# A graph layer on one core: row statistics piece by piece, and work moved into the waits of the tail

**Profiler page.** How to read it: one execution, slowest core, us unless ns; L and a number is a source line. 1 busy time by engine, 2 the same in 40 slices (tenths; PEclk the granted TensorE clock), 3 DMA queues, 4 the chain that set the end, 5 groups by cost and what they waited for, 6 DMA issues and landing times.

```text
span 2100.6 us, 20784 instructions
## 1 busy us (share of the span) xinstructions
PE 1162.9 (55%) x7010; PEld 1061.4 (51%) x7010; DVE 987.2 (47%) x1722; ACT 933.3 (44%) x1106; POOL 1530.3 (73%) x1628
## 2 busy tenths in 40 slices
PE   4555555555555555555555555555555555555546
PEld 3555445554455545555455545555445555455544
DVE  6454444444444444444444444444444444444444
ACT  3544444444444444444444444444444444444433
POOL 3777777777777777777777777777777777777770
PEclk9666666666666666666666666666666666666666
DMA  8544444444444444444444444444444444444421
GB/s 235 147 109 105 105 105 105 105 112 115 113 105 105 105 105 105 106 107 114 115 109 105 105 105 105 105 105 109 116 114 107 105 105 105 105 105 105 114 61 38
DMA packets 101987, 228.42 MB, mean 109 GB/s; under 512 B 45184, under 2 KB 65460, under 8 KB 91636
## 3 DMA queue, kind: packets, MB, share of 16 engines
q1 hardware_dynamic: 47588, 120.63, 23.1%
q0 software_dynamic: 51584, 105.75, 20.1%
q10 hardware_dynamic: 2704, 0.66, 0.1%
HBM read 218.91 MB, written 8.00 MB: 108 GB/s over the span
## 4 chain that ended last, share of the span: by engine, by line
POOL 69%; issue 23%; DMA 2%; PE 2%; DVE 2%; ACT 1%; SPq 0%; POOLq 0%; DVEq 0%; ACTq 0%
POOL p_rows L396 69%; DMA p_rows<-p_tab,src_all 1%; PE bank L575 1%; DMA q_tab<-s 1%; PE bank L624 0%; PE bank L718 0%; DMA dst_b<-dst_row 0%; DVE bank L897 0%; PE bank L728 0%; DMA x_sb<-x 0%; ACT ref L497 0%; PE bank L660 0%; PE bank L568 0%; ACT s L516 0%; ACT comb L484 0%
## 5 line engine op out<-in xcount | busy, mean ns | idle before, releaser
L396 POOL DMA_INDIRECT p_rows<-p_tab,src_all x1612 | 1523.2, 945 | 522.1 <-issue 488.8
L613 PE MATMUL bank<-q_win,comb 128*128 128x128 f32 x3224 | 626.3, 363 | 433.1 <-ACT s L516 427.0
L613 PEld LDWEIGHTS bank<-q_win,comb 128*128 128x128 f32 x3224 | 558.2, 265 | 473.6 <-issue 407.3
L897 DVE TENSOR_TENSOR bank<-bank,p_rows 128x512 f32<-128x512 f32 x403 | 281.8, 699 | 982.4 <-DMA p_rows<-p_tab,src_all 974.7
L516 ACT ACTIVATE s<-bank 128x512 f32<-128x512 f32 x403 | 240.4, 597 | 1020.5 <-DVE bank L897 1019.5
L624 PE MATMUL bank<-hot,v 128*65 128x96 f32 x3224 | 450.9, 327 | 394.0 <-DVE v L891 393.7
L624 PEld LDWEIGHTS bank<-hot,v 128*65 128x65 f32 x3224 | 435.6, 202 | 415.6 <-DVE v L891 415.2
L484 ACT ACTIVATE comb<-dst_b,row_of 96x1024 f32<-96x1024 int32 (+1 forms) x162 | 217.5, 1343 | 24.2 <-DMA dst_b<-dst_row 24.1
L490 ACT ACTIVATE comb<-comb,ones 96x1024 f32<-96x1024 f32 (+1 forms) x162 | 218.8, 1351 | 2.7
L861 DVE TENSOR_TENSOR hot<-bank,rel 128x960 f32<-128x960 f32 x162 | 184.8, 1142 | 0.0
L884 DVE TENSOR_TENSOR prod<-s,bank 128x512 f32<-128x512 f32 (+2 forms) x163 | 131.7, 808 | 70.6 <-ACT s L516 70.6
(11 more groups left out here) (107 smaller groups left out, 289.8 us busy)
## 6 DMA issues: line engine op xcount, KB each, us to landing
dst_b<-dst_row SPq DMA_DIRECT2D x80, 960.0 KB, 6.6
p_rows<-p_tab,src_all POOLq DMA_INDIRECT x1612, 2.6
comb<-efT SPq DMA_DIRECT2D x80, 320.0 KB
q_win<-q_tab SPq DMA_DIRECT2D x81, 48.0 KB
p_tab<-s SPq DMA_DIRECT2D x12, 256.0 KB, 2.6
q_tab<-s SPq DMA_DIRECT2D x12, 256.0 KB, 5.9
out<-s SPq DMA_DIRECT2D x6, 256.0 KB, 2.3
x_sb<-x SPq DMA_DIRECT2D x2, 512.0 KB, 5.5
```

The costliest lines, as they stand in the source:

```text
L396: pool.indirect_dma_start(p_rows[:, a, t * H2:(t + 1) * H2], None, p_tab, bass.IndirectOffsetOnAxis(src_all[:, g * TG + t:g * TG + t + 1], ...
L613: last = nc.tensor.matmul(ps_z[q][:, (t % TQ) * H2:(t % TQ + 1) * H2], comb[:, a, t * P:(t + 1) * P], q_win[:, a, :], start=True, stop=True)
L897: nc.vector.tensor_tensor(ps_z[q][:], ps_z[q][:], p_rows[:, a, q * 512:(q + 1) * 512], ALU.add).then_inc(z_ok, 1)
```

**Old kernel.**

- time, median of 3 runs: 2107.59 us (2107.26 to 2109.02)
- the profiled execution: time, span: 2102.3 us, 2100.6 us
- busy: GpSimd, TensorE, VectorE, ScalarE: 73%, 55%, 47%, 44%
- chain that ended last: GpSimd gathers, issue, DMA: 69%, 23%, 2%
- first gather issued: 38.90 us after the span's start
- last gather issued: 2052.10 us

**Computes.**

```python
h = jnp.maximum(_layernorm(x, axis=-1), 0.0)          # x: 6250 nodes x 64
# 206250 edges, sorted by receiver (dst): 64 + 64 + 32 features into two 64-wide branches
msg_in = concatenate([h[src], h[dst], edge_attr_32], axis=-1)
messages = silu(msg_in @ W1 + b1) @ W2 + b2
att = softmax(silu(msg_in @ Wa1 + ba1) @ Wa2 + ba2, axis=0)     # over all edges
aggregated = segment_sum(messages * att, dst, num_segments=6250)
x = x + silu(concatenate([h, aggregated], axis=-1) @ Wu1 + bu1) @ Wu2 + bu2
```

**Change tried.** At the start, each piece gets its own sum, mean, variance and root; before, the first two pieces went through one root together, and the third piece's centring came ahead of the second's scaling. ScalarE's squares and roots of the second and third piece take new places in its order. A gather of 128 rows of `x`, whose output is not used, is issued early. The load of the first edge features goes ahead of the last five stores to `p_tab`. In the tail, three own products go ahead of the last group's sums, ScalarE runs an Exp on a constant column after the last SiLU, the last one-hots move behind the maximum, the addition of the last full group's sums moves behind the logits, and VectorE reads the branch's flag before it waits for the last sums.

```diff
@@ GpSimd, before the gathers
+            pool.wait_ge(src_ld[0], 16)
+            pool.indirect_dma_start(hot[:, 0:D], None, x, bass.IndirectOffsetOnAxis(src_all[:, 0:1], 0)).then_inc(warm, 16)
             rows_stored(pool, NB + 1)
@@ SyncE, in the loop of the p_tab stores (b = 0 to 12)
                 store_rows(p_tab, p_t, b, b)
-            sp.wait_ge(var_ok, 3)
-            load_ef(sp, 0, 0, ef_ld[0])
-            load_ef(sp, 1, 1, ef_ld[1])
+                if b == 7:
+                    sp.wait_ge(var_ok, 3)
+                    load_ef(sp, 0, 0, ef_ld[0])
+                    load_ef(sp, 1, 1, ef_ld[1])
@@ ScalarE, start
             square(0)
+            root(1, *PIECES[0])
             square(1)
-            root(2, 0, PIECES[1][1])
             node_rows(0)
             for b in range(NB + 1):
                 if b < NB:
                     node_rows(b + 1)
                 take_p(b)
                 if b == 1:
+                    root(2, *PIECES[1])
+                if b == 4:
                     square(2)
-                if b == 3:
+                if b == 5:
                     root(3, *PIECES[2])
@@ VectorE, start (total(h) is the sum that centre(h) did itself before)
-            centre(0)
-            centre(1)
-            variance(0)
-            variance(1)
-            inverse_root(1, 0, PIECES[1][1])
-            normalise(0)
-            centre(2)
-            normalise(1)
-            variance(2)
-            inverse_root(2, *PIECES[2])
-            normalise(2)
-
+            total(0)
+            centre(0)
+            for h in range(3):
+                if h < 2:
+                    total(h + 1)
+                variance(h)
+                inverse_root(h + 1, *PIECES[h])
+                normalise(h)
+                if h < 2:
+                    centre(h + 1)
+
+            dve.wait_ge(warm, 16)
@@ ScalarE, tail
             groups(act, group)
+            nc.scalar.activation(rz[:], ones[:, 0:1], ACT.Exp)
             weights(LAST, 0)
@@ TensorE, tail
             column_max(LAST)
             spread_max(LAST)
+            pe.wait_ge(silu_ok, LAST * NQ + TL // TQ)
+            for b in range(2, 5):
+                own_part(b)
             pe.wait_ge(zp_ok, 1)
-            pe.wait_ge(silu_ok, LAST * NQ + TL // TQ)
             nc.tensor.matmul(ps_zall, ones[:], zp[:], start=True, stop=True).then_inc(zall_done, 1)
             sums(LAST)
...
-            own_part(2)
             for b in range(UB + 1):
                 aggregate(b)
-                if 3 + b <= UB:
-                    own_part(3 + b)
+                if b < 2:
+                    own_part(5 + b)
                 if b > 0:
                     new_rows(b - 1)
@@ VectorE, last group
                     logits(a, q, q + 1, silu_ok, g * NQ + q + 1, s_ok, g * 4 + q * 2)
-                    if q == Q - 2:
-                        add_part(g - 1, 1 - a)
-                        one_hots(g, 0)
-                        one_hots(g, 1)
...
                 nc.vector.tensor_reduce(pmax[:], lgb[:, 0:TL], AX.X, ALU.max).then_inc(pmax_ok, 1)
+                add_part(g - 1, 1 - a)
@@ VectorE, tail
             nc.vector.tensor_copy(last_neg[:], neg_max[:, LAST:NG]).then_inc(low_ok, 1)
+            one_hots(LAST, 0)
+            one_hots(LAST, 1)
             dve.wait_ge(w_ok, 2 * NG)
...
             total_weight(zall_done, zall_ok, rz_ok, scale_ok)
-            dve.wait_ge(part_done, NG)
-            win = acc[:, bass.ds(node, WIN)]
-            nc.vector.scalar_tensor_tensor(win, win, fade[0:U1, 0:1], ps_part[0:U1, 0:WIN], ALU.mult, ALU.add).then_inc(acc_ok, 1)
-            dve.wait_ge(acc_ok, NG)
-
             misfit = dve.value_load(flag[0:1, 0:1], min_val=0, max_val=1)
             with dve.If(misfit == 1):
...
+            dve.wait_ge(part_done, NG)
+            win = acc[:, bass.ds(node, WIN)]
+            nc.vector.scalar_tensor_tensor(win, win, fade[0:U1, 0:1], ps_part[0:U1, 0:WIN], ALU.mult, ALU.add).then_inc(acc_ok, 1)
+            dve.wait_ge(acc_ok, NG)
```

More of the change, by code:

```diff
@@ L166, in build @@
         ps_u = [bank[3], bank[4], bank[0], bank[1], bank[2]]
-        ps_zall = bank[0][:, 0:1]
+        ps_zall = bank[7][:, 2 * P + D:2 * P + D + 1]
         ps_y = [bank[6], bank[7]]
@@ L200, in build @@
                                     "w", "v", "hot", "part", "acc", "step"))
-        turn = sem("turn")
+        turn, warm = sem("turn"), sem("warm")
         g_acc0, g_dve, g_silu, g_rel = sem("g_acc0"), sem("g_dve"), sem("g_silu"), sem("g_rel")
@@ L707, in _ @@
                 nc.tensor.matmul(ps_zall, ones[:], zp[:], start=True, stop=True).then_inc(g_zall, 1)
+                own_part(2)
+                own_part(3)
                 pe.wait_ge(g_scale, 1)
@@ L750, in _, with total @@
             var, std, inv, t1, t2, scale = (stat[:, i, :] for i in (0, 3, 4, 1, 2, 5))
+            def total(h):
+                ts = slice(*PIECES[h])
+                dve.wait_ge(x_ld[h], 32 if h == 2 else 16)
+                chain(nc.vector.tensor_reduce(stat[:, 4, ts], x_sb[:, ts, :], AX.X, ALU.add))
             def centre(h):
                 ts, big = slice(*PIECES[h]), [P, PIECES[h][1] - PIECES[h][0], D]
-                dve.wait_ge(x_ld[h], 32 if h == 2 else 16)
-                chain(nc.vector.tensor_reduce(stat[:, 0, ts], x_sb[:, ts, :], AX.X, ALU.add))
-                chain(nc.vector.tensor_scalar(stat[:, 1, ts], stat[:, 0, ts], 1.0 / D, None, ALU.mult))
+                chain(nc.vector.tensor_scalar(stat[:, 1, ts], stat[:, 4, ts], 1.0 / D, None, ALU.mult))
                 nc.vector.tensor_tensor(xc[:, ts, :], x_sb[:, ts, :], stat[:, 1, ts].unsqueeze(2).broadcast_to(big), ALU.subtract).then_inc(xc_ok, 1)
@@ L1073, in _ @@
                 nc.vector.memset(ref[:], 1.0).then_inc(g_acc0, 1)
-                dve.wait_ge(g_acc0, 4)
+                nc.vector.memset(fade[:, 0:1], 1.0).then_inc(g_acc0, 1)
+                nc.vector.memset(ps_part[0:U1, 0:WIN], 0.0).then_inc(g_acc0, 1)
+                dve.wait_ge(g_acc0, 6)
+            dve.wait_ge(part_done, NG)
+            win = acc[:, bass.ds(node, WIN)]
+            nc.vector.scalar_tensor_tensor(win, win, fade[0:U1, 0:1], ps_part[0:U1, 0:WIN], ALU.mult, ALU.add).then_inc(acc_ok, 1)
+            dve.wait_ge(acc_ok, NG)
             def rescale(b):
```

**Outcome.** New time over old: 1.0017, so close to no change.

| | before | after |
|---|---|---|
| median of 40 runs | 2109.1 us | 2111.9 us |
| lowest to highest | 2103.38 to 2112.85 us | 2109.47 to 2113.5 us |
| the profiled execution: time, span | 2102.3 us, 2100.6 us | 2111.68 us, 2110.0 us |
| first gather issued | 38.90 us | 48.56 us |
| last gather issued | 2052.10 us | 2061.16 us |

The ratio of the times is 1.0017, with a 95% interval from 1.0012 to 1.0022: the changed kernel is slower by 0.0017 x 2109.1 = 3.6 us (2.5 to 4.6). The two profiled executions lie 9.4 us apart, because that of before is one of its quickest; the times of before spread over 9.5 us, those of after over 4.0.

What follows compares the result with a forecast made beforehand. GpSimd's gathers were taken to bound the kernel between start and tail. Start +7, early gather -0.3 and tail -6.3 made +0.4 us: 2108 us, range 2103 to 2114; chances faster 0.14, within 0.2% 0.66, slower 0.20.

Steps and rivals of the forecast that it cites:

- the gathers carry a shift of the start to the end: Between start and tail: 1612 GpSimd gathers of 0.945 us, nearly without another wait, so a shift moves the end one for one.
- how the new order delays block 8: Start: ScalarE's second square, second root and third square hold back node rows, block 4 (about 25.2) and block 8 (near 33.8 us).
- what that delay is worth: Start: block 8 is 6 us late, 7 with TensorE's lower clock in new gaps and edge features ahead of five stores.
- the way to 12 us of loss: Start, strongest way to the other side: lower clock through blocks 4 to 12, time 2113 us; slower overall had chance 0.20.
- the early gather and the early edge features: Start: the early gather gives back some 0.3 us; edge features ahead of five stores share in raising the loss from 6 to 7.
- the tail's waits: Tail: last addition 2.8 us earlier, Exp's 1.28 us load gone, most of 3.59 us under the sums; rescaling starts 4 us earlier.
- delay the sums: Tail: three own products placed ahead of the last sums may delay these by 1 to 2 us.
- fewer own products behind it: Tail, after the rescaling starts: fewer own products at 2.08 us between the aggregates give about 2.3 us more.
- the tail's -6.3 us: Tail: the rescaling 4 us earlier and about 2.3 us from fewer own products, summed as a gain of 6.3 us.

**Why the prediction was right in its sum and wrong in two of its terms.**

**Main cause.** The change is 0.17% slower (3.6 us of 2109.1), because two of its edits lose more (10 to 12 us) than the others gain (8.2 us). One is the new order of the statistics at the start, which brings the first gather 3.9 to 4.4 us later; the other is the three own products placed ahead of the last sums, with which TensorE does the last blocks at 1.2 instead of 2.4 GHz, 3.9 instead of 2.1 us each. With only the products put back the ratio to the kernel before was 0.9990 instead of 1.0017 (5.7 us), with only the order put back 0.9995 (4.6 us), and with both put back 0.9961: 8.2 us faster than before, with an interval of 0.9945 to 0.9977.

**Right: the gathers carry a shift of the start to the end.** GpSimd's 1612 gathers took 0.945 us each before and after, with 0.30 us of issue; the stretch from the first to the last gather was 2012.6 us after, and 2013.2 and 2012.8 in two traces of before. It does vary between executions: in two traces of other kernels of this case it was 2015.3 and 2015.4 us.

**Right: how the new order delays block 8.** It was said that the first piece gains nothing, since ScalarE's second square stands ahead of the first node rows, that block 4 waits for the second root until about 25.2, and that block 8 waits for the third square until about 33.8 us. The trace shows TensorE waiting 1.48 us for block 4 (from 23.0 to 24.5) and 2.46 us for block 8, which starts at 34.13. The new order alone, put on the kernel before, made it slower by 6.5 us (3.6 to 9.7).

**Mis-sized: what that delay is worth.** It was called 6 us, and 7 with the lower clock and the edge features (no row priced that last 1 us). The 6 were read against the start of one trace, in which TensorE had quick products from block 3 on, but the sum was added to the median of the times of before, 2107.59 us, and that trace is of one of the quickest executions, 2102.3 us. A second execution of the same kernel, 2108.4 us, had slow products in all 13 blocks (1.23 us for eight, against 0.72), block 8 at 30.06 and the first gather at 45.76 instead of 38.90. At that slow pace the order costs less, since TensorE itself then comes late to block 8. Three pairs of traces, slow at the start in both (but for one block of one trace), differ there in it alone: 48.56 against 44.66 us for the first gather in the changed kernel with the new and the old order, 48.62 against 44.27 with the own products put back in both, and 49.91 against 45.76 on the kernel before. That is 3.9 to 4.4 us. The slow pace, named in the prediction as the way to 12 us of loss, did hold after the change, but three of the four traces with the old order have it too, so it is no cost of the change in full. That it also makes the spread of the times of before, 2103 to 2113 us, fits but is not shown.

**Mis-sized, and one with the wrong sign: the early gather and the early edge features.** The first was booked as a gain of 0.3 us, the second as a part of a loss of 1 us. Pairs of traces that differ at the start in these two alone give the first gather 1.1 to 1.5 us earlier with them (44.66 and 44.27 against 45.76 us with the old order, 48.56 and 48.62 against 49.91 with the new). The last store is issued at much the same time (40.64 and 40.23 against 40.42 us); what shrinks is the time from it to the first gather, to 4.0 or 4.1 from 5.3 us. In the kernel with TensorE's waits filled up it took 5.4 us in spite of both edits. Which of the two does it was not tried. The first gather's own time fell from 1.10 to 0.94 us.

**Right, up to the rescaling: the tail's waits.** The last addition no longer waits for the sums, Exp's table loads ahead of the maximum, and the branch goes under the sums. It was said that the rescaling would start 4 us earlier; it started 6.4 us earlier, counted from the last gather. The products put ahead did not delay the sums, as had been feared by 1 to 2 us: TensorE was through with them at 2071.86 us, VectorE with the weighted rows, which the sums need, at 2072.5; and the sums themselves took 2.19 instead of 4.10 us at the full clock. These quicker sums gained nothing, though: with the products put back they took 3.85 us and the rescaling started as soon, 15.8 us after the last gather. How the 6.4 us divide between the edits was not tried.

**Wrong: that fewer own products behind it give about 2.3 us more.** The sum took the own products off this stretch and left all else in it at the pace that the trace of before shows, 2.1 us a block at the end. That pace belongs to the clock of the moment, and the clock was not in the sum. With the products ahead, the full clock (2.4 GHz) was granted from 2066 to 2080 us, over the own products, the sums and 3.6 us of waiting, and 1.2 GHz from there to the end: 33.1 us from the rescaling to the end, against 26.3. In all three traces with the products ahead a window of 10 us near the end has a granted clock of 0.50 or 0.51 and 34 to 36 instructions of TensorE; in all five with the products in their old place it has 1.00 and 60, with TensorE busy throughout in all eight; the same eight products took 2.08 us after and 1.16 before. So the 6.4 us won up to the rescaling were lost behind it, and the tail's -6.3 us became 0.3 to 0.8 us of loss.

The Trainium skill, page "TensorE: Matmul & The Clock Gate", section "What's actually happening", has two levels of the clock, 1.2 and 2.4 GHz. The windows of the tail agree: those near the end stand at 0.50 or 0.51, or at 1.00.

**Luck: that the sum lay near.** Against the second trace of before, the start lost 2.8 us where 6.7 were forecast, and the tail lost 0.8 where 6.3 of gain were forecast. The two errors, 3.9 us one way and 7.1 the other, cancel in part.

**Open.** Why the clock did not rise again in those 26 us. That the places of the three products decide it is shown by moving them; by what rule, no run here tells. With the products ahead, TensorE also waits twice for 0.8 us on ScalarE between 2079 and 2085 us, which it does not with the products put back; but from 2085.55 us on it ran without a wait for 20 us, and the clock stayed down.

**What to carry to other kernels.**

Before work of an engine whose clock varies is moved ahead into a wait, look at which stretch has the high clock now and which will have it then: an instruction's duration in the trace is that of its moment. Here the change is best kept without the moved products and the new order: the other edits together are worth 8.2 us, of which 5.2 of the 7.0 us between two traces lie in the tail. Where the start of a kernel is quick in one trace, take a second trace before sizing a delay against it; and where a chain is split into pieces, look at what each in-order engine places ahead of the first piece's consumers.

**What the runs showed of the hardware that was not expected.**

The same kernel, with the same order, ran its first products at either pace in two executions: eight products in 0.71 to 0.73 us from 23.8 us on, or in 1.23 us until past 36 us, which moved the first gather by 6.9 us. The window from 25 to 30 us lists a granted clock of 1.00 in both traces of before, first and second:

```profile
25.00:30.00 5.00, 4.70 (x49) 3.35 (x48) 3.54 (x12) 3.96 (x14) 0.00 (x0) 1.00 0.76 223
```

```profile
25.00:30.00 5.00, 5.00 (x30) 3.41 (x29) 2.75 (x9) 2.88 (x10) 0.00 (x0) 1.00 0.47 143
```

49 instructions of TensorE against 30 under one granted clock: at the start the durations tell the pace, and the listed clock doesn't. It stands at 1.00 from 10 us on, before TensorE's first instruction at 17.3 us. The slow pace there is 1.7 times the quick one (1.23 to 0.72 us), close to the 1.8 between the two levels in the tail (2.08 to 1.16 us), so a lower clock is likely; no row lists it. The Trainium skill's page "TensorE: Matmul & The Clock Gate", section "Seeing it yourself", warns that the clock's events in a trace have been unreliable; these two rows agree with it.
